# A graph network kernel: the edge lists of gathered blocks loaded by SyncE instead of GpSimd in the second layer

### Which function is being tuned?

```python
def _L0_gnn_ref(x, W0, b0, W1, b1, W2, b2, edge_src, edge_dst):
    for i in range(depth):                       # 2
        h_self = x @ W1[i] + b1[i]
        h_nb = x @ W0[i] + b0[i]
        agg = segment_sum(h_nb[edge_src], edge_dst, num_segments=n)
        x = concatenate([h_self, agg], axis=-1) @ W2[i] + b2[i]
        x = x / std(x, axis=-1, ddof=1, keepdims=True)
    return x

x = x + _L0_gnn_ref(relu(layernorm(x)), ..., src, dst)
x = x + _L1_gnn_ref(relu(layernorm(x)), ..., src, dst, edge_attr_32, ...)   # the gated layer
```

### Which lines change?

In the second layer the two loads of a block's edge lists move from GpSimd's queue to SyncE's. They were indirect transfers with one offset per partition; now SyncE loads the block's first edge number into a register and issues two plain transfers of 128 x 34 numbers from that address. SyncE does so ahead of the block transfers of the middle step of each gathered block, after waiting for the first pair of that block. The semaphore of the lists is split by place. The padding behind the two lists grows from 64 to 4,352 numbers. The first layer keeps its indirect loads.

```diff
-PADS = 64
+PADS = ZE
...
+        def edge_pads(sp, reg, to_src, to_dst, z, rec_in):
+            sp.reg_load(reg, z_idx[0:1, bass.ds(z, 1)])
+            at = sp.snap(reg, min_val=0, max_val=E)
+            for to, table in ((to_src, src_pad), (to_dst, dst_pad)):
+                sp.dma_start(to, table[bass.ds(at, ZE), :].rearrange("(p t) o -> p (t o)", p=P)).then_inc(rec_in, 16)
...
                 @block.sync
+                    def block_runs(r, z, slot):
+                        sp.wait_ge(z_rel_done, r * NZ + z + 1)
+                        hold(sp)
+                        sp.wait_ge(z_done, r * (NZ * ZP) + (z * ZP + 1))
+                        hold(sp)
+                        edge_pads(sp, z_reg, z_src[:, slot, :], z_dst[:, slot, :], z, z_rec[slot])
                     def step(r, i, u, dense, chain, z):
                         d, n = 2 * i + u, r * ND + 2 * i + u
+                        if not chain:
+                            sp.wait_ge(moved, r + 1)
+                            hold(sp)
+                            block_runs(r, 0, 0)
+                        if z and z[2] == 1:
+                            block_runs(r, 2 * z[0] + z[1] + 1, 1 - z[1])
                         if not dense:
                             return
...
                 @block.gpsimd
-                        pool.wait_ge(moved, r + 1)
-                        hold(pool)
-
-                        def block_runs(z):
-                            pool.wait_ge(z_rel_done, r * NZ + (z + 1))
-                            hold(pool)
-                            edge_runs(pool, z_src[:, z % 2, :], z_dst[:, z % 2, :], z, z_rec)
-
-                        block_runs(0)
                         for z in range(NZ):
-                            pool.wait_ge(z_rec, r * (32 * NZ) + (32 * z + 32))
+                            pool.wait_ge(z_rec[z % 2], recs(r, z // 2, z % 2))
                             hold(pool)
                             for t in range(ZT):
                                 pool.wait_ge(z_done, r * (ZP * NZ) + (ZP * z + (t + ZP) // 2 + 1))
                                 hold(pool)
                                 edge_rows(pool, z_got[:, t % ZP, :], z_src[:, z % 2, :], t, z_tile[t % ZP])
-                                if t == 20 and z + 1 < NZ:
-                                    block_runs(z + 1)
```

More of the change, by code:

```diff
@@ L150, in gnn @@
         z_now = sb("z_now", [P, NZ])
-        z_idx = sb("z_idx", [P, NZ], I32)
+        z_idx = sb("z_idx", [P, NZ + 1], I32)
         cb = nc.dram_tensor("cb", (CB_ROWS, 2), F32, kind="Internal").ap()
@@ L467, in edge_tables @@
                 z_lim_i, z_lim = tmp("z_lim_i", [1, ZROUNDS], I32), tmp("z_lim", [1, ZROUNDS])
-                src_end, dst_end = tmp("src_end", [1, PADS], I32), tmp("dst_end", [1, PADS], I32)
+                src_end, dst_end = tmp("src_end", [P, ZT], I32), tmp("dst_end", [P, ZT], I32)
                 viol, ones, sorted_f = tmp("viol", [P, 1]), tmp("ones", [P, P]), tmp("sorted_f", [P, 1])
@@ L499, in _ @@
                     sp.wait_ge(ends_set, 2)
-                    sp.dma_start(src_pad[E:E + PADS, :].rearrange("(q e) o -> q (e o)", q=1), src_end[:, :])\
+                    sp.dma_start(src_pad[E:E + PADS, :].rearrange("(q e) o -> q (e o)", q=P), src_end[:, :])\
                         .then_inc(pad_out, 16)
-                    sp.dma_start(dst_pad[E:E + PADS, :].rearrange("(q e) o -> q (e o)", q=1), dst_end[:, :])\
+                    sp.dma_start(dst_pad[E:E + PADS, :].rearrange("(q e) o -> q (e o)", q=P), dst_end[:, :])\
                         .then_inc(pad_out, 16)
@@ L913, in edge_runs, with recs @@
             pool.indirect_dma_start(to_dst, None, dst_pad, at).then_inc(rec_in, 16)
+        def edge_pads(sp, reg, to_src, to_dst, z, rec_in):
[3 more added lines that the diff above has]
+                sp.dma_start(to, table[bass.ds(at, ZE), :].rearrange("(p t) o -> p (t o)", p=P)).then_inc(rec_in, 16)
+        def recs(r, b, h):
+            held = NBODY + 1 - h
+            return r * (32 * held) + (32 * b + 32)
         def edge_rows(pool, to, of_src, t, sem):
@@ L1079, in _ @@
                     dve.wait_ge(z_now_set, 1)
-                    dve.tensor_copy(z_idx[:, :], z_now[:, :]).then_inc(moved, 1)
+                    dve.tensor_copy(z_idx[:, 0:NZ], z_now[:, :]).then_inc(moved, 1)
                     def z_relative(r, z, h):
@@ L1197, in step @@
                             hold(dve)
-                            dve.tensor_copy(z_idx[:, :], z_now[:, :])
+                            dve.tensor_copy(z_idx[:, 0:NZ], z_now[:, :])
                             dve.tensor_scalar(first_edge[:, :], first_edge[:, :], float(EW), None, ALU.add)\
@@ L1404, in second_layer @@
                                         "part_out", "y_out", "e0_in", "part_rel")))
-                (moved, z_now_set, z_rec, z_rel_done, z_hots, z_done, z_ready, z_used, z_summed, z_stat_done,
+                (moved, z_now_set, z_rel_done, z_hots, z_done, z_ready, z_used, z_summed, z_stat_done,
                  z_var, z_std_done, z_rstd, z_row_done, z_turned, z_kept, z_out, z_mid_done, z_shifted,
                  z_pre_done, z_pre_kept, z_mid_out, z_pre_out) = names(
-                    *(tag + n for n in ("moved", "z_now_set", "z_rec", "z_rel_done", "z_hots", "z_done",
+                    *(tag + n for n in ("moved", "z_now_set", "z_rel_done", "z_hots", "z_done",
                                         "z_ready", "z_used", "z_summed", "z_stat_done", "z_var", "z_std_done",
@@ L1412, in second_layer @@
                 z_tile = [names(tag + f"z_tile{t}")[0] for t in range(ZP)]
+                z_rec = [names(tag + f"z_rec{k}")[0] for k in range(2)]
                 y_ready, x_ready, half_done = ([names(tag + f"{n}{k}")[0] for k in range(2)]
@@ L1442, in _ @@
                     regs = [sp.alloc_register(f"{tag}e0_{k}") for k in range(TB)]
+                    z_reg = sp.alloc_register(f"{tag}z_at")
                     sp.sem_inc(part_out, 32)
+                    def block_runs(r, z, slot):
[4 more added lines that the diff above has]
+                        edge_pads(sp, z_reg, z_src[:, slot, :], z_dst[:, slot, :], z, z_rec[slot])
                     def step(r, i, u, dense, chain, z):
                         d, n = 2 * i + u, r * ND + 2 * i + u
+                        if not chain:
[4 more added lines that the diff above has]
+                            block_runs(r, 2 * z[0] + z[1] + 1, 1 - z[1])
                         if not dense:
@@ L1512, in _, with z_relative @@
                     dve.tensor_copy(z_now[:, :], z_first[:, :]).then_inc(z_now_set, 1)
+                    dve.memset(z_idx[:, NZ:NZ + 1], 0)
                     dve.wait_ge(z_now_set, 1)
-                    dve.tensor_copy(z_idx[:, :], z_now[:, :]).then_inc(moved, 1)
-                    def z_relative(at, z, h):
-                        dve.wait_ge(z_rec, at * 32 + 32)
+                    dve.tensor_copy(z_idx[:, 0:NZ], z_now[:, :]).then_inc(moved, 1)
+                    def z_relative(r, at, z, b, h):
+                        dve.wait_ge(z_rec[h], recs(r, b, h))
                         hold(dve)
@@ L1572, in step @@
                         if z and z[2] == 0:
-                            z_relative(at, 2 * z[0] + z[1], z[1])
+                            z_relative(r, at, 2 * z[0] + z[1], z[0], z[1])
                         for j in runs(z) if z else []:
@@ L1632, in step @@
                         if not dense:
-                            dve.wait_ge(z_rec, r * (32 * NZ) + 32 * NZ)
+                            dve.wait_ge(z_rec[0], recs(r, NBODY, 0))
+                            dve.wait_ge(z_rec[1], recs(r, NBODY - 1, 1))
                             hold(dve)
```

### What does the profiler show before the change?

How to read it: one execution, slowest core, us unless ns; L and a number is a source line. 1 busy time by engine, 2 the same in 40 slices (tenths; PEclk the granted TensorE clock), 3 DMA queues, 4 the chain that set the end, 5 groups by cost and what they waited for, 6 DMA issues and landing times.

```text
span 7219.5 us, 140400 instructions
## 1 busy us (share of the span) xinstructions
PE 6379.0 (88%) x37124; PEld 5527.4 (77%) x37125; DVE 3798.9 (53%) x14355; ACT 2504.0 (35%) x4837; POOL 4908.8 (68%) x4962
## 2 busy tenths in 40 slices
PE   1099999999988998987999999999999999999998
PEld 1088888888876766666888888888888888888887
DVE  7557787777622222224555555555555555555554
ACT  3056666666511111112233333333233323333333
POOL 1237777777447766656777777777777777777776
PEclk8569999999879999995555555555555555555555
DMA  4256565656578887873333333333333333333332
GB/s 152 87 161 216 212 217 212 216 209 216 181 244 277 284 278 267 272 242 90 94 95 94 94 94 94 94 94 94 94 94 94 94 95 94 94 94 94 94 94 79
DMA packets 497100, 1082.33 MB, mean 150 GB/s; under 512 B 263914, under 2 KB 356211, under 8 KB 457891
## 3 DMA queue, kind: packets, MB, share of 16 engines
q1 hardware_dynamic: 212030, 593.86, 23.3%
q0 software_dynamic: 211632, 454.72, 23.0%
q10 hardware_dynamic: 73074, 29.50, 1.5%
HBM read 778.73 MB, written 302.12 MB: 150 GB/s over the span
## 4 chain that ended last, share of the span: by engine, by line
POOL 41%; issue 13%; POOLq 0%; DMA 0%; PE 0%; DVE 0%; DVEq 0%; ACT 0%; SPq 0%; ACTq 0%
POOL g_got L1908 41%; POOLq L1904 0%; POOLq L180 0%; DMA g_idx<-idx_dram 0%; PE g_seg L2011 0%; DMA g_got<-rows_p,g_idx 0%; DMA g_x_row<-x_mid 0%; DMA out<-g_row 0%; DVEq L1917 0%; ACT L2035 0%; POOLq L1880 0%; DVE g_sums L1920 0%; SPq L429 0%; DVE g_row L2094 0%; PE g_node L1983 0%
## 5 line engine op out<-in xcount | busy, mean ns | idle before, releaser
L1908 POOL DMA_INDIRECT g_got<-rows_p,g_idx x3125 | 2958.0, 947 | 1021.8 <-issue 1021.8
L2001 PE MATMUL g_edge<-w_edge,g_attr 32*128 32x192 f32 (+2 forms) x7500 | 2360.1, 500 | 30.8 <-DMA g_attr<-in_edge_t 30.8
L2001 PEld LDWEIGHTS g_edge<-w_edge,g_attr 32*128 32x128 f32 x7500 | 2044.8, 327 | 98.2 <-issue 74.6
L2011 PEld LDWEIGHTS g_seg<-g_hot,g_msg 128*97 128x97 f32 x6250 | 1067.1, 280 | 571.4 <-DVE g_sums L1920 347.0
L2101 DVE TENSOR_TENSOR g_got<-g_got,g_edge 128x960 f32<-128x960 f32 x625 | 721.5, 1154 | 1440.9 <-DMA g_got<-rows_p,g_idx 1434.7
L2011 PE MATMUL g_seg<-g_hot,g_msg 128*97 128x32 f32 x6250 | 1143.0, 350 | 265.1 <-DVE g_sums L1920 254.6
L2046 ACT ACTIVATE g_got<-g_got 128x480 f32<-128x480 f32 x625 | 376.6, 603 | 2723.0 <-DVE g_got L2101 2723.0
L916 POOL DMA_INDIRECT a_z_got<-g_rows,a_z_src x816 | 969.8, 1189 | 304.7 <-issue 223.2
L882 ACT ACTIVATE blk<-a_build 128x784 bf16<-128x784 f32 x1184 | 966.5, 823 | 469.5 <-PE a_build L877 466.7
L1267 PE MATMUL a_y<-g,blk 128*128 128x288 bf16 x7252 | 1073.9, 287 | 0.2 <-ACT blk L882 0.2
L1715 PE MATMUL b_y<-g,blk 128*128 128x288 bf16 x7252 | 1007.4, 290 | 15.0 <-DMA blk<-blocks_a 15.0
(11 more groups left out here) (273 smaller groups left out, 4671.1 us busy)
## 6 DMA issues: line engine op xcount, KB each, us to landing
blocks_a<-blk SPq DMA_DIRECT2D x148, 1568.0 KB
blk<-blocks_a SPq DMA_DIRECT2D x148, 1568.0 KB
g_got<-rows_p,g_idx POOLq DMA_INDIRECT x3125
g_attr<-in_edge_t SPq DMA_DIRECT2D x625, 80.0 KB
g_rows<-g SPq DMA_DIRECT2D x38, 360.0 KB
a_z_got<-g_rows,a_z_src POOLq DMA_INDIRECT x816
b_z_got<-g_rows,b_z_src POOLq DMA_INDIRECT x816
y_rows<-t_own SPq DMA_DIRECT2D x38, 240.0 KB
```

What stands on the lines that cost most here:

```text
L1908: pool.indirect_dma_start(got[:, k, t * pitch:t * pitch + width], None, table, bass.IndirectOffsetOnAxis(idx[:, at:at + 1], axis=0))\
L2001: i = pe.matmul(p_edge[:, RING3[k], a:b], edge[:, k, t * P:(t + 1) * P], w_edge[:, a - first:b - first], start=True, stop=True)
L2011: i = pe.matmul(p_seg[:, 0:WIN], msg[:, k, t, :], hot[:, k, t, :], start=t == 0, stop=t == TPC - 1)
```

### What were the times without the change?

| | before |
|---|---|
| median of 3 executions | 7221.03 us (7220.78 to 7225.81) |
| the profiled execution, its own time | 7221.46 us |
| its span in the trace | 7219.5 us |
| GpSimd gathers of the second layer | 816, from 2051.8 to 3210.5 us |
| TensorE busy in the span | 6379.0 us (88%) |
| GpSimd busy in the span | 4908.8 us (68%) |
| share of DMA in the second layer (2500 to 2700 us) | 0.82 at 276 GB/s |

### What was predicted before the run?

In the second layer TensorE's own work was taken to nearly fill the time, interrupted chiefly by 95.4 us of waits for gathered rows. Sum: 7221 - 58 + 12 = 7175 us, range 7147 to 7204.

### What happened to the run time?

The edit cost 0.61% of the run time.

| | before | after |
|---|---|---|
| median | 7220.9 us | 7263.4 us |
| ratio to before | | 1.0061, 95% interval 1.0046 to 1.0075 |
| second layer, first to last dense product | 2050.5 to 3246 us: 1195.5 | 2045.9 to 3281.6 us: 1235.7 |
| granted clock there (1.0 is 2.4 GHz) | 0.98 | 0.94 |
| GpSimd busy in the kernel | 4908.8 us | 4842.5 us |

The kernel became 42 us slower. The second layer alone grew by 40.2 us, so the loss lies there. Of all executions reported here one was slow, with 10149 us; it is among the four of the kernel with the short hold, whose median of 7160.77 us would be 7158.32 without it.

What follows compares the result with a forecast made beforehand.

Steps and rivals of the forecast that it cites:

- GpSimd loses two issues per block, 23 x 2.5 = 58 us off the path: Second layer, 23 blocks: the last gather goes out 2.5 us earlier and most of a 2.73 us wait goes, 58 us.
- SyncE's hold sends one half block some 9 us later, and the transfers bunch up: SyncE waits for a block's first pair; a 1,568 KB half block goes later, transfers bunching in the block's first two thirds.
- The bunch costs 0.4 us per block, 10 us: Second layer: landings may get slower where the critical gathers land, taken as 0.4 us per block, 10 us added.
- SyncE had slack, so the products should not wait for blocks: SyncE waited 1,080 us for TensorE before the change, so products should not wait for block transfers.
- a later first transfer: Added cost of 2 us in the forecast sum, beside the 10 us for slower landings.
- The strongest way to the other side: blocks arrive 4 us late, 7260 us: Held-back transfers reach TensorE about 4 us late per block, 96 us against 58: 7260 us; slower by over 0.2% given 0.05.
- The terms can be added: The forecast summed its gain and added costs over the kernel: 7221 - 58 + 12 = 7175 us.
- TensorE's own work is 46.6 us per block less 4.1 of waits: Second layer, per block: GpSimd's 34 x 1.25 = 42.5 us of gathers are as long as this work.
- the earlier wait: A 1.4 us wait in the same block that may go too; little of it was counted.

### Why was the prediction wrong?

I forecast 7175 us with a range of 7147 to 7204; it took 7263.4 us. The main cause of the outcome: the wait for a gathered block's first pair, which SyncE now makes ahead of the half-block transfers, bunches these transfers. Under the bunch two 48 KB stores of the dense block before, its sum (y_rows) and the row that the norm is taken of (x_mid), land late. VectorE waits for them, and TensorE waits 147.6 us for the normed row that hangs on them (14.2 us before). With the same list loads sent one step later, where SyncE waits for nothing of weight, the kernel took 7163.25 us: in the changed kernel this wait (the hold, below) costs 100 us.

- *GpSimd loses two issues per block, 23 x 2.5 = 58 us off the path.* Right in sum: without the wait in SyncE the kernel took 7163.25 us, 56 us less than the kernel before beside it (7219.06 us). The waits for gathered rows fell from 95.4 to 53.9 us there, and those for the one-hot matrices, which VectorE makes for the gathered rows, from 15.7 to 11.5 us, 46 us together. TensorE was busy in the layer for 1062.6 us, not 1074.7, with the same instructions: some 12 us came that way, for which the forecast had no term. So the sum fits better than its mechanism, which is luck.
- *SyncE's hold sends one half block some 9 us later, and the transfers bunch up.* Right. In the block read, SyncE issued the first held half block 10.5 us and the second 3.6 us later than before, counted from the block's first pair, so three went out within 4 us. With the hold shortened so that only the second half waited, the kernel took 7160.77 us.
- *The bunch costs 0.4 us per block, 10 us.* This is the step that failed, in size and in kind: the hold costs 100 us. I looked only at the landings of gathers, and these were in time: 1.1 us of waits for rows and one-hots are left, where the same kernel without the hold has 65.4. The landings that mattered were those of the stores. VectorE waited 108.3 us for the store of y_rows already before the change (22 waits), and behind it the row was ready 4.2 us before TensorE turned to it, in the block read. The release came 3.2 us after the issue of that store and now comes 8.9 us after it; the store of x_mid, which had not been waited for, held VectorE until 12.8 us after its issue. The row came 7.7 us later within the block, against 4.2 us of slack, 1.4 of which had been TensorE's wait for a gather and went with it; so TensorE stood for 5.08 us. With the hold kept, but VectorE waiting only for the stores of two blocks before instead of the block before, the waits for the row fell to 13.9 us and the kernel took 7117.4 us.
- *SyncE had slack, so the products should not wait for blocks.* Right, and beside the point. They waited once, 16.8 us at the start (15.0 before), 1.8 us more, where I had taken 2 us for a later first transfer.
- *The strongest way to the other side: blocks arrive 4 us late, 7260 us.* The time was nearly the measured one by luck, since the path was another: TensorE never waited for a block behind the first, and with the held-back transfers kept and only VectorE's waits for the two stores loosened the kernel took 7117.4 us.
- *The terms can be added.* Not stated, but used. SyncE's wait costs 14 us with the lists on GpSimd (7232.75 against 7219.06), 100 us with the lists on SyncE, and gains 46 us when VectorE waits only for the stores of two blocks before. In all three pairs it took waits for gathered rows and one-hots away from TensorE, 46, 64 and 30 us; what it added in waits for the row was 56, 130 and 0 us. Some of this is one lateness that covers another: while TensorE stands for the row, the gathers catch up (36.0 us of waits for gathered rows with the hold and no late row, 1.1 in the changed kernel), and the time that it stands for gathers is not paid again for the row (about 35 us with the lists on GpSimd, an estimate from the starts in the timeline). Why the row was late in only 14 of 24 blocks with the lists on GpSimd is open.
- *TensorE's own work is 46.6 us per block less 4.1 of waits.* The 46.6 is too low: from first pair to first pair the block read took 49.5 us, and a block of the kernel before 48.8 us on average. It carried only the choice to count little of the earlier wait.
- *TensorE's clock* had no term. The layer grew by 94 us from the kernel without the hold (1141.7) to the changed one (1235.7). TensorE's waits for the row and for gathers and one-hots went from 17.9 + 53.9 + 11.5 = 83.3 us to 147.6 + 1.1 = 148.7 us, 65 us more. The remaining 29 us go with the granted clock, 0.98 there and 0.94 here: TensorE was busy for 1062.6 us there and 1092.4 here with the same products. In the block read, the rows behind the wait of 5.08 us show 0.50, which is 1.2 GHz, for about 6 us.

Two pages of the Trainium skill bear on this. "DMA: Bandwidth & Descriptors", section "Issuing engines are not separate DMA queues", says that what SyncE and ScalarE issue is carried out by the same 16 DMA engines. By that rule a store issued by ScalarE has to share them with SyncE's half blocks, and the trace agrees, with 8.9 us against 3.2 us from issue to release for the same store. "TensorE: Matmul & The Clock Gate", section "Part 1: The HAM clock gate (the "warmup" mystery)", says that the clock falls to 1.2 GHz when the engine has been idle and comes back with work; the trace agrees, with a granted clock of 0.50 behind the wait of 5.08 us.

### What carries over to other kernels?

Before a wait is put ahead of large transfers on a queue, list everything else that shares the DMA engines in the stretch into which they will be pushed, small stores above all, and look which of their landings something waits for already. A store that is waited for one iteration later can come onto the path when the engines fill. Waiting only for the store that used the same place, with a semaphore for each place, took it off here, for 146 us; without the bunch it was worth nothing (7162.98 us against 7163.25). For one of the two stores the second place was there already, and only the count was missing. And place a load that needs a condition where the condition is already true: one step later in SyncE's program was worth 100 us.

### What did the runs show that I had not expected?

- A hold of transfers can help: with the stores off the path, the kernel with the hold took 7117.4 us and the one without 7162.98 us. Its waits for rows are shorter (longest 1.2 us against 2.5 and, for one-hots, 2.8 us), and its clock over the layer was 1.00. With one place too the hold shortened these waits. The cause was not isolated.
- Total time waited is not the whole price: in the kernel with two places for each store and the hold all waits within the layer but the first, for a block, were at most 1.7 us and the clock over the layer stayed at 1.00, while in the changed kernel a wait of 5.08 us was followed by about 6 us at 0.50.
- A plain list load from an address in a register took SyncE 0.34 and 0.38 us to issue in the block read, where the indirect loads of the same lists kept GpSimd busy for 0.95 and 0.99 us on average.
